# Attention's output projection, norm and modulation of the next row tile, done in pieces between the feed-forward products of the present tile

### What is the reference?

```python
tp = _swiglu(time_emb @ w_t1 + b_t1) @ w_t2 + b_t2
shift1, scale1, shift2, scale2 = jnp.split(tp, 4, axis=-1)
h = _rmsnorm(x, g1) * (1.0 + scale1[:, None, :]) + shift1[:, None, :]
x = x + _mha(h, w_qkv, b_qkv, w_ao, b_ao, n_head)
h = _rmsnorm(x, g2) * (1.0 + scale2[:, None, :]) + shift2[:, None, :]
x = x + _ffn(h, w_fc, b_fc, w_fo, b_fo)      # w_fc 512 x 4096, w_fo 2048 x 512, swiglu between
```

### What does the change do?

`stage_c` and both calls of `stage_d` become one `stage_cd`. The first tile's projection, norm and modulation are done first. Then the first half of the feed-forward runs over tiles 0 to 7, and while tile q runs, tile q+1 is projected (two of its four 128-row pieces at each of the chunks f = 2 and 3), normed (f = 4), and transposed and modulated (two channel chunks at each of f = 5 and 6). `h` of the next tile is written straight to the SBUF buffer the products read, and stored for the second half. The second half goes over the tiles in reverse order, its weights are loaded and split during the last tile of the first half, and the first two tiles of it find `h` and the rows still in SBUF. The hidden products keep one PSUM bank each; the projection and the transposes have one each. Nothing in the arithmetic changes.

```diff
+    def both(self, name, shape):
+
+        with self.nc.sbuf_tensor(f"{self.stage}_{name}_f", shape, F32) as plain:
+            pass
+        return plain, self.sb(name, shape, F32R)
...
-def stage_c(nc, io, keep, scratch):
+def stage_cd(nc, io, keep, scratch, out):
...
+        u_hi = m.sb("u_hi", [P, 2, TB], F32R)
+        u_f, u_lo = m.both("u_lo", [P, 2, TB])
+        ps_y, ps_a, ps_g, ps_p, ps_t = m.ps("y", SUB), m.ps("a", 1), m.ps("g", 1), m.ps("p", 1), m.ps("t", 1)
...
+        P_AT, T_AT = 2, 5
...
+        def first_half(eng, tile):
+            for q in range(2):
+                tile(q, q // 2, q % 2, True)
+            with eng.Fori(1, NJ - 1) as it:
                 for s in range(2):
-                    body(it, s, None)
+                    tile(2 * it + s, it, s, True)
+            tile(TILES - 2, NJ - 1, 0, True)
+            tile(TILES - 1, NJ - 1, 1, False)
+
+        def second_half(eng, tile):
+            tile(TILES, NJ - 1, 1, True)
+            tile(TILES + 1, NJ - 1, 0, True)
+            with eng.Fori(0, NJ - 2) as it:
+                for s in (1, 0):
+                    tile(TILES + 2 + 2 * it + (1 - s), it, s, True)
+            tile(2 * TILES - 2, NJ - 2, 1, True)
+            tile(2 * TILES - 1, NJ - 2, 0, False)
...
+            load_outputs(0, 0)
+            load_x(0, 0)
+            for n in range(2):
+                load_weights(n)
+            load_x(0, 1)
+            for n in range(2, NF):
+                load_weights(n)
+                if n == 3:
+                    sp.wait_ge(xT_done, KT)
+                    load_outputs(0, 1)
+
+            def tile(q, it, s, more):
+                nit, ns = (it, 1) if s == 0 else (it + 1, 0)
+                if not isinstance(q, int) or 0 < q < TILES - 1:
+                    pit = it - 1 if s == 0 else it
+                    store_y(yv, q - 1, pit, 1 - s)
+                    sp.wait_ge(y_stored[1 - s], 64 * (pit + 2))
+                    sp.nop(nofuse=True)
+                    load_x(nit, ns)
+                if isinstance(q, int) and q >= TILES - 2:
+                    if not more:
+                        for n in range(NF, 2 * NF):
+                            load_weights(n)
+                    return
+                sp.wait_ge(h_ready, KT * (q + 1))
+                sp.nop(nofuse=True)
+                for name, src in (("h_hi", h_hi), ("h_lo", h_lo)):
+                    sp.dma_start(h_dram[name][s, :, :, bass.ds(it * TB, TB)], f32(src[s][:])).then_inc(h_stored[s], 16)
+                sp.wait_ge(xT_done, KT * (q + 2))
+                sp.nop(nofuse=True)
+                load_outputs(it + 1, s)
+
+            first_half(sp, tile)
...
+            def normalise(c):
+                pool.wait_ge(o_in, 16 * (GH + 1) * (c + 1))
+                for k in range(KT):
+                    pool.tensor_tensor(oa_f[:, k, :], oa_f[:, k, :], ob_f[:, k, :], ALU.mult).then_inc(on_ready, 1)
+                for k in range(KT):
+                    pool.wait_ge(ohi_ready, KT * c + k + 1)
+                    pool.tensor_tensor(oa[:, k, :], oa_f[:, k, :], f32(ob[:, k, :]), ALU.subtract).then_inc(olo_ready, 1)
+
+            def add_biases(c, it, s):
+                for i in range(SUB):
+                    if i % 2 == 0:
+                        pool.wait_ge(x_in[s][i // 2], 16 * (it + 1))
+                    pool.tensor_tensor(y[s][:, i, :], y[s][:, i, :], bao[:], ALU.add).then_inc(xb_ready, 1)
+                pool.wait_ge(xn_done, SUB * (c + 1))
+                for i in range(SUB):
+                    pool.tensor_tensor(y[s][:, i, :], y[s][:, i, :], bfo[:], ALU.add).then_inc(bf_ready, 1)
+
+            normalise(0)
+            pool.wait_ge(bias_in, 32)
+            add_biases(0, 0, 0)
+
+            def tile(q, it, s, more):
+                if more:
+                    normalise(q + 1)
+                    add_biases(q + 1, it + s, 1 - s)
+
+            first_half(pool, tile)
...
+            def gate(q, f, half):
+                n = NF * q + f
+                act.wait_ge(g_ps, n + 1)
+                act.wait_ge(fo_done, n + 1)
+                t = C_BFC + F // P + half * NF + f
+                act.activation(u_f[:, f % 2, :], ps_g[:, 0, :], ACT.Silu, bias=chan[:, t:t + 1]).then_inc(sg_ready, 1)
+
+            def round_u(q, f):
+                n = NF * q + f
+                act.wait_ge(uf_ready, n + 1 + 1)
+                act.activation(u_hi[:, f % 2, :], u_f[:, f % 2, :], ACT.Copy).then_inc(uhi_ready, 1)
...
+            def squares(c, s, i):
+                act.wait_ge(x2_ready, SUB * c + i + 1)
+                if i or not isinstance(c, int) or c:
+                    act.wait_ge(ss_done, SUB * c + i)
+                act.activation(junk[:], y[s][:, i, :], ACT.Square, accum_out=ss[:, i:i + 1]).then_inc(ss_done, 1)
+
+            def roots(c):
+                act.wait_ge(ms_ready, c + 1)
+                act.activation(root[:], ms[:], ACT.Sqrt).then_inc(sqrt_done, 1)
+
+            def scale_rows(c, s):
+                act.wait_ge(rstd_ready, c + 1)
+                for i in range(SUB):
+                    act.activation(oa_f[:, i, :], y[s][:, i, :], ACT.Copy, scale=rs[:, i:i + 1]).then_inc(xn_done, 1)
+
+            def round_h(c, s, k):
+                act.wait_ge(hf_ready, KT * c + k + 1)
+                act.activation(h_hi[s][:, k, :], h_f[s][:, k, :], ACT.Copy).then_inc(hhi_done, 1)
...
+            def tile(q, it, s, more):
+                c, cs = q + 1, 1 - s
                 for f in range(NF):
-                    n = NF * (2 * it + s) + f
-                    act.wait_ge(g_ps, n + 1)
-                    act.wait_ge(uf_ready, n + 1)
-                    t = C_BFC + F // P + half * NF + f
-                    act.activation(sg[:, f % 2, :], ps_g[:, f % 2, :], ACT.Silu, bias=chan[:, t:t + 1]).then_inc(sg_ready, 1)
-                    act.wait_ge(uf_ready, n + 1 + 2)
-                    act.wait_ge(fo_done, n + 1)
-                    act.activation(u_hi[:, f % 2, :], uf[:, f % 2, :], ACT.Copy).then_inc(uhi_ready, 1)
-                    if split and f + 2 < NF:
-                        split(f + 2)
-
-            run(act, body, split)
+                    nq, nf = (q, f + 1) if f < NF - 1 else (q + 1, 0)
+                    if more and f == P_AT + 1:
+                        squares(c, cs, 1)
+                    if more and f == P_AT + 2:
+                        squares(c, cs, 3)
+                        roots(c)
+                    gate(nq, nf, 0 if more or f < NF - 1 else 1)
+                    if more and f == P_AT:
+                        squares(c, cs, 0)
+                    if more and f == P_AT + 1:
+                        squares(c, cs, 2)
+                    if more and f in (T_AT, T_AT + 1):
+                        round_h(c, cs, 2 * (f - T_AT))
+                    round_u(nq, nf)
+                    if more and f == 0:
+                        round_outputs(c)
+                    if more and f == P_AT + 2:
+                        scale_rows(c, cs)
+                    if more and f in (T_AT, T_AT + 1):
+                        round_h(c, cs, 2 * (f - T_AT) + 1)
+                    if isinstance(q, int) and q == 0 and f + 3 < NF:
+                        split(f + 3)
+                    if not more and f:
+                        split(NF + f - 1)
+
+            first_half(act, tile)
...
+            def value(q, f, half):
+                n = NF * q + f
+                dve.wait_ge(a_ps, n + 1)
+                dve.wait_ge(sg_ready, n + 1 + 1)
+                t = C_BFC + half * NF + f
+                u = u_f[:, f % 2, :]
+                dve.scalar_tensor_tensor(u, ps_a[:, 0, :], chan[:, t:t + 1], u, ALU.add, ALU.mult).then_inc(uf_ready, 1)
+                dve.wait_ge(uhi_ready, n + 1)
+                dve.tensor_tensor(u_lo[:, f % 2, :], u, f32(u_hi[:, f % 2, :]), ALU.subtract).then_inc(ulo_ready, 1)
...
+            def residual(c, s, i, ps):
+                dve.wait_ge(xb_ready, SUB * c + i + 1)
+                dve.wait_ge(ps_done, SUB * c + i + 1)
+                dve.tensor_tensor(y[s][:, i, :], ps, y[s][:, i, :], ALU.add).then_inc(x2_ready, 1)
+
+            def statistics(c):
+                dve.wait_ge(ss_done, SUB * (c + 1))
+                dve.tensor_scalar(ms[:], ss[:], 1.0 / D, EPS, ALU.mult, ALU.add).then_inc(ms_ready, 1)
+                rms_newton(dve, ms, root, rs, e, sqrt_done, c + 1, own, 4 * c, rstd_ready)
+
+            def modulate(c, s, k, ps):
+                dve.wait_ge(xT_done, KT * c + k + 1)
+                dve.tensor_scalar(h_f[s][:, k, :], ps, cond_ab[:, s, A2, k:k + 1],
+                                  cond_ab[:, s, B2, k:k + 1], ALU.mult, ALU.add).then_inc(hf_ready, 1)
+
+            def split_h(c, s, k):
+                dve.wait_ge(hhi_done, KT * c + k + 1)
+                dve.tensor_tensor(h_lo[s][:, k, :], h_f[s][:, k, :], f32(h_hi[s][:, k, :]), ALU.subtract).then_inc(h_ready, 1)
...
+            def tile(q, it, s, more):
```

(182 more changed lines are left out.)

400 lines of the change are left out of this document (104 added, 296 removed).

### What did one profiled run look like?

One profiled execution on the slowest core, in us unless ns is written; L12 is line 12 of the kernel. 1 busy time (PEld: TensorE's weight loads), 2 busy tenths in 40 slices (PEclk: granted clock), 3 DMA queues, 4 the chain that ended last, 5 costly groups with the idle time before them and its releaser, 6 DMA issues. The chain is left out here.

```text
span 3558.8 us, 53024 instructions
## 1 busy us (share of the span) xinstructions
PE 3200.1 (90%) x15180; PEld 2062.1 (58%) x15180; DVE 1938.6 (54%) x3062; ACT 1530.7 (43%) x2784; POOL 1739.5 (49%) x796
## 2 busy tenths in 40 slices
PE   5999699999899989999899994443999997999999
PEld 5777444444444444444444442333888886888887
DVE  2666487787678767787687773434322121322222
ACT  1333046676676756777577672332211111211111
POOL 0555348888688877888688886563000000100000
PEclk9999779999999999999999997766999999999999
DMA  4455549898788978898798986655311211411210
GB/s 169 146 161 161 153 97 200 178 199 174 167 192 177 195 155 184 186 191 192 151 196 172 197 187 156 193 161 177 130 48 61 81 48 63 142 55 47 94 48 24
DMA packets 178300, 508.05 MB, mean 143 GB/s; under 512 B 24891, under 2 KB 42411, under 8 KB 144943
## 3 DMA queue, kind: packets, MB, share of 16 engines
q0 software_dynamic: 36240, 248.53, 34.3%
q1 hardware_dynamic: 131284, 233.58, 21.9%
q10 hardware_dynamic: 10512, 22.81, 1.9%
HBM read 175.18 MB, written 93.62 MB: 76 GB/s over the span
## 5 line engine op out<-in xcount | busy, mean ns | idle before, releaser
L737 DVE TENSOR_REDUCE b_mpart<-b_m 128x1 f32<-128x512 f32 x2136 | 1325.8, 683 | 401.2 <-PE b_m L787 397.1
L676 ACT ACTIVATE b_pt<-b_s 128x512 f32<-128x512 f32 x2048 | 1113.9, 596 | 521.1 <-PE b_s L812 465.4
L715 POOL TENSOR_TENSOR b_acc<-b_acc,b_pt 128x2048 f32<-128x2048 f32 x225 | 1047.1, 4654 | 169.8 <-DMA b_pt<-b_pt 168.3
L812 PE MATMUL b_s<-b_qs,b_ks 98*128 98x512 f32 x2050 | 890.4, 434 | 42.4 <-ACT b_pt L676 41.9
L787 PE MATMUL b_m<-b_ks,b_qs 96*128 96x512 f32 x2136 | 785.7, 414 | 20.8 <-issue 20.5
L812 PEld LDWEIGHTS b_s<-b_qs,b_ks 98*128 98x128 f32 x2050 | 386.4, 188 | 693.0 <-ACT b_pt L676 641.1
L864 PE MATMUL b_o<-b_pt,b_vg 128*32 128x512 f32 x4096 | 548.0, 607 | 0.0
L787 PEld LDWEIGHTS b_m<-b_ks,b_qs 96*128 96x128 f32 x2136 | 416.6, 195 | 95.4 <-DVE b_mpart L737 26.3
L1249 DVE SCALAR_TENSOR_TENSOR d_uf<-d_a,keep_chan,d_sg 128x512 f32<-128x512 f32 x128 | 96.1, 751 | 577.7 <-PE d_a L1277 577.7
L1201 POOL DMA_DIRECT2D d_raw<-in_w_fc x32 | 23.9, 754 | 586.9 <-POOLq L1126 495.8
L1220 ACT ACTIVATE d_sg<-d_g,keep_chan 128x512 f32<-128x512 f32 x128 | 88.0, 688 | 419.8 <-PE d_g L1277 419.8
(11 more groups left out here) (127 smaller groups left out, 3411.8 us busy)
## 6 DMA issues: line engine op xcount, KB each, us to landing
b_pt<-b_pt POOLq DMA_DIRECT2D x225, 1024.0 KB, 8.0
b_ks<-scratch_qk_hi SPq DMA_DIRECT2D x36, 512.0 KB, 5.3
b_qs<-scratch_qk_hi SPq DMA_DIRECT2D x68, 256.0 KB, 5.8
scratch_qk_hi<-a_q_hi SPq DMA_DIRECT2D x64, 256.0 KB
scratch_qk_lo<-a_q_lo SPq DMA_DIRECT2D x64, 256.0 KB
d_h_hi<-scratch_h_hi SPq DMA_DIRECT2D x16, 1024.0 KB, 7.4
d_h_lo<-scratch_h_lo SPq DMA_DIRECT2D x16, 1024.0 KB, 9.7
d_y<-scratch_y SPq DMA_DIRECT2D x16, 1024.0 KB, 8.1
```

What stands on the lines that cost most here:

```text
L676: act.activation(pt[:, kt % RING, h, :], ps_s[:, i % LEAD, :], ACT.Exp, scale=SCALE).then_inc(p_ready, 1)
L715: pool.tensor_tensor(acc[slot][:], acc[slot][:], pt[:, (2 * n + 3) % RING, :, :], ALU.add).then_inc(pool_added, 1)
L737: dve.tensor_reduce(mpart[slot][:, i // 4, i % 4:i % 4 + 1], ps_m[:, i % EARLY, :], AX.X, ALU.max).then_inc(max_done, 1)
L812: pe.matmul(ps_s[:, i % LEAD, :], ks[kslot][0:QR, h, kt * P:(kt + 1) * P], qs[qslot][0:QR, h, :], start=True, stop=True).then_inc(st_done, 1)
```

### How fast was the old version?

| what | before |
|---|---|
| device time, median of 3 | 3562.36 us |
| profiled execution | 3560.96 us |
| its span | 3558.8 us |
| mean granted TensorE clock | 0.946 |
| TensorE busy | 3200.1 us (90%) |
| VectorE busy | 1938.6 us (54%) |
| ScalarE busy | 1530.7 us (43%) |
| GpSimd busy | 1739.5 us (49%) |

### What did the forecast say?

TensorE was taken to set feed-forward time, and waits on GpSimd the stage before. Span: 2233 + 1050 (halves) + 102 (inserted work) + 14 (waits) + 7 (last rows) = 3406 us; predicted 3409 us, 8 in 10 within 3390 to 3450 us.

### What happened to the run time?

Run time went down by 4.7%.

| what | before | after |
|---|---|---|
| device time, median of 4 | 3562.7 us (3561.84 to 3563.12) | 3394.64 us (3391.97 to 3397.85) |
| ratio | | 0.9528, 95% interval 0.9517 to 0.954 |
| span of the profiled execution | 3558.8 us | 3395.0 us |
| mean granted TensorE clock | 0.946 | 0.968 |
| TensorE busy | 3200.1 us (90%) | 3189.8 us (94%) |

The change made the kernel 168 us faster, 4.7%. Busy times hardly moved: the time came out of TensorE's idle stretches.

A forecast was written before the change was run, and what follows sets the result against it.

The forecast's parts named there:

- the inserted work: Seven tiles' projections and transposes in the full-clock TensorE stream: 10.9 us products plus 3.7 us transposes a tile, 102 us.
- the last rows: End of the kernel, after both feed-forward halves: 7 us of the span.
- Where it was bound: End of kernel: TensorE never stops in feed-forward halves; in attention-output it works 122.39 of 298.00 us, waiting for GpSimd.
- The first tile: Stays in the open: first product at 2202.37 us, 15 us products, about 16 us for the rest, feed-forward near 2233 us.
- The feed-forward products: Both feed-forward halves, with no product added by the change: 1050 us.
- The waits at the tiles' ends: Last modulated chunk due just as TensorE asks for it: 2 us a tile allowed, 14 us.
- The gap between the halves: Between the feed-forward halves TensorE does nothing for 20 us; the change removes this.
- The strongest way to be wrong: Shared single banks, in-order queues or late loads: TensorE waits over 20 us in each of first eight tiles; about 3575 us; slower 0.04.

### Why the prediction held, and where its terms were off

The kernel was forecast at 3409 us, within 3390 to 3450 us, and took 3394.64 us. The main cause of the measured 168 us: the attention-output work of seven of the eight row tiles no longer leaves TensorE waiting for the chain through VectorE, ScalarE and GpSimd, because feed-forward products run meanwhile. Put back between the tiles, with loads, stores and barriers as in the changed kernel, that work made the kernel 3527.08 us, 132 us slower than the changed one: 100 us of it were waits of TensorE (121.5 us against 21.3), the rest mostly half clock behind them. Of the 100 us, 45 us were waits between pieces that share one PSUM bank; the kernel before had four banks for the projection and four for the transposes and did not have these waits. So 132 us is what the overlap is worth with the changed kernel's banks; with more banks it would be less, and how much less was not measured.

Step by step, in spans (forecast 3406 us, measured 3395.0 us). The misses went both ways: the feed-forward began 5 us late, while the inserted work with its waits took 14 us less than forecast, the products 1 us less and the last rows 1.5 us less (5.5 instead of 7), so the total is closer than the inserted work alone.

- **Where it was bound.** The forecast said that TensorE sets the time in the feed-forward and waits on other engines in the stage before it. Held: from the first projection product to the first hidden product the kernel before took 2481.56 - 2202.37 = 279 us for eight tiles, the last 23 us of them the change of stages; the changed kernel took 27.6 us for one, and its feed-forward has TensorE busy 78.7 of 80 us with one of the other seven inside. GpSimd, for which TensorE waited in the stage before, was itself held up there by ScalarE, whose rounded outputs stand in its queue behind the tile's modulated chunks. From 2184 to 2482 us in the kernel before (busy, mean ns, idle before):

```profile
L957 POOL TENSOR_TENSOR c_o_lo<-c_o,c_o_hi 128x512 fp32r<-128x512 f32 x32 | 39.5, 1265 | 86.9 <-ACT c_o_hi L997 86.9
```

  So the wait was for the whole chain and not for GpSimd's speed.
- **The first tile.** Forecast: first product at 2202 us as before, the feed-forward from 2233 us. Measured: 2210.68 and 2238.25 us. Of the 8.3 us late, 5.8 us arose ahead of the stage, in unchanged code whose time varies (its last reciprocal at 2174.6 us before, 2176.1 to 2185.3 us in six profiles of changed kernels). The other 2.5 us lie in the stage: GpSimd began 15.2 us after the first load was issued instead of 14.3, and its four subtractions took 6.37 us instead of 4.92, while VectorE was splitting weights beside them. The chain itself took 27.6 us instead of the forecast 31: 12.6 us of projection products instead of 15, and 15.0 instead of 16 for the rest.
- **The feed-forward products.** Forecast 1050 us for both halves, measured 524.3 + 524.7 = 1049.0 us in the kernel before, each half from its first to its last product; they cost the same in the changed one, where 4608 of them plus all that was put in between took 1151.2 us.
- **The inserted work: the largest mis-sized term.** Forecast 102 us, and 14 us of waits besides, 116 us together. Measured 1151.2 - 1049.0 = 102.2 us together, of which 10.1 us are waits. The 1049.0 us hold two starts at half clock and the 1151.2 us one, since the second half now starts without a gap; with these 2.2 us added back the insertions took 94 us, 13.5 us a tile. Forty-eight products take 11.1 us (twelve of them 2.77 us, from 2425.93 to 2428.70 us in the timeline), so 16 transposes, with what they hold up in the products behind them, take 2.4 us, 0.15 us each, not the 0.23 us of the forecast, which leaned on a mean of 310 ns taken at a mixed clock.
- **The waits at the tiles' ends.** Forecast 2 us each, measured 1.1 to 1.3 us each. The mechanism was the one named, as the chain of waits of the changed kernel shows (start, length, what):

```profile
2471.43 2.79 PE e_a L1307 x12
...
2474.34 0.76 DVE e_u_lo_f L1186
2475.12 0.64 ACT e_u_hi L1085
2475.79 0.69 DVE e_u_lo L1188
2476.48 0.73 DVE e_h_lo_f L1202
2477.23 0.64 ACT e_h_hi L1109
2477.89 0.70 DVE e_h_lo L1207
2478.60 0.12 issue
2478.72 3.03 PE e_g L1307 x12
```

  The last hidden product ends, VectorE and ScalarE finish that chunk first and only then modulate, round and split the last chunk of `h`: 4.3 us in a row, of which TensorE's last transposes and output product cover 3.0 us; 1.3 us stay open.
- **The gap between the halves.** Forecast as gone, 20 us. It is gone: TensorE is busy 80.00 of the 80 us in which the halves meet. With the second half's weights alone loaded late and split two chunks ahead, the kernel took 3402.96 us, 8 us more. That the remainder of the old gap went with the store, the barrier and the reload of `h` fits the traces and was not tested by itself.
- **What is left to the merged stages.** With both overlaps undone (the work between the tiles, the second half's weights loaded late) the kernel took 3535.33 us, 26.6 us under the kernel before. That is a balance, not the price of the barriers: on the one side 23 us in which TensorE had nothing to do between the stages before (2458.2 to 2481.56 us, while `h` is stored and then `h` and weights are loaded), about 10 us of the gap between the halves, and GpSimd's and ScalarE's preparation of the attention output, which stays under the products; on the other 45 us of waits for the single banks. The parts were not measured by themselves.
- **The strongest way to be wrong** was waits of over 20 us in each of eight tiles from single banks, in-order queues or late loads, for some 3575 us. Its price was too high by its own terms: only seven tiles carry inserted work, and seven times 20 us on 3409 us is 3549 us, still under the kernel before. Single banks were real in kind, at 8 us a tile: with the same work in two lumps instead of eight pieces, so that the single bank's round trip to VectorE is seen three times in a row, the kernel took 3451.33 us, 57 us more. Of these 57 us, 35 us were waits and the rest was mostly half clock. The eight pieces avoid it: between two of them stand at least twelve feed-forward products, 2.7 us, which cover VectorE's 0.7 to 0.8 us. Late loads did not bite either: in the tile at 2400 us GpSimd's low parts were done at 2419.7 us, and the first projection piece, behind its hidden product, started at 2425.93 us, 6 us later.

### What carries over to other kernels?

Where a stage leaves TensorE idle in a chain of small steps on other engines, and the next stage has TensorE busy with the others half idle, the first belongs under the second, one tile ahead; the gain is the chain's waits plus the half clock behind them, provided that the other engines have the room (here VectorE was busy 26 of 80 us with the inserted work in). Cut the inserted work so that each piece's round trip to another engine lies behind a full chunk of the other products (here twelve of them): two lumps of the same work gave a third of the gain back. Merged stages without that overlap were only 27 to 36 us faster than separate ones, with one bank where the separate ones had four. Splitting the late-loaded weights a single chunk later in ScalarE's and VectorE's order cost 19 us (3422.22 against 3402.96 us).

### What did the runs show of the hardware?

**The clock fell among short transposes with short waits.** With four groups of four transposes in a row and three waits of 1.0 to 1.1 us between them, the granted clock fell from 1.00 to 0.50 between 2398 and 2402 us and stayed there until about 2407 us. In the same kernel three waits of 0.95 to 1.32 us before pieces of twelve 512-column products (2361 to 2370 us), and in the changed kernel the single 1.1 to 1.3 us at each tile's end, left it at 1.00. With the work in two lumps, the clock made some 20 of the 56 us lost against eight pieces. The Trainium skill, page "TensorE: Matmul & The Clock Gate", section "What's actually happening", names two levels, 1.2 and 2.4 GHz; the trace agrees, with products 0.43 us apart at 0.50 and 0.227 us apart at 1.00.

**Tiny VectorE instructions beside GpSimd took as long as a GpSimd instruction, and once as long as twelve.** In the kernel before, from the timeline (start, length):

```profile
2216.80 15.30 DVE L1058 TENSOR_SCALAR c_ms<-c_ss 128x4 f32<-128x4 f32 x1 [0.94 <-ACT c_junk L1003]
...
2217.16 5.02 POOL L962 TENSOR_TENSOR c_x<-c_x,c_bao 128x512 f32<-128x512 f32 x4
...
2222.14 5.03 POOL L969 TENSOR_TENSOR c_y<-c_x,c_bfo 128x512 f32<-128x512 f32 x4
2227.12 4.95 POOL L952 TENSOR_TENSOR c_o<-c_o,c_r 128x512 f32<-128x512 f32 x4
...
2254.98 1.09 DVE L1058 TENSOR_SCALAR c_ms<-c_ss 128x4 f32<-128x4 f32 x1 [5.55 <-ACT c_junk L1003]
...
2257.32 1.20 DVE L70 TENSOR_TENSOR c_newton<-c_newton,c_ms 128x4 f32<-128x4 f32 x1
```

In the first tile the operation on 128x4 elements ended at 2232.10 us, when the twelfth of GpSimd's operations in a row had ended, at 2232.07 us. That happened once. In the next six tiles GpSimd worked as steadily, and the same operation took 0.89 to 1.09 us; in the last, with GpSimd idle, it took 0.17 us. The small steps behind it took up to 1.2 us each, about one GpSimd operation of 1.25 us. In the changed kernel GpSimd waits for the scaled rows while the statistics are worked out, and the same operation has 170 ns:

```profile
L1197 DVE TENSOR_SCALAR e_ms<-e_ss 128x4 f32<-128x4 f32 x8 | 1.4, 170 | 5.5 <-ACT e_junk L1096 5.5
```

The Trainium skill, page "SBUF — State Buffer", section "Who interferes with whom", says that VectorE and GpSimd share one pair of ports under an exclusive lock, held for a whole instruction, and that `tensor_scalar` and a `tensor_tensor` with both inputs in SBUF are among the VectorE instructions that can meet it; by that rule such an instruction waits for the GpSimd one in front of it. The trace agrees in the six tiles where about one instruction's time was lost, and not in the first, where twelve of GpSimd's went first; why is open. No run here took the overlap away by itself in the kernel before, so how much of the outer stage's 279 us it made is not measured.
